# First experts of a two-layer attention and expert kernel: both products as three float32r products of parts, with W1 loaded and split in the first attention

## The edit

W1 and b1 are loaded at the start of the first attention, into an arena whose space the second attention uses later for two of its tensors. In the last row of that attention ScalarE rounds W1 to a high part in float32r and VectorE subtracts to make the low part, in eight pieces each. W2 is split in the same way at the start of the first experts, between the work of the first two tiles. Each product becomes three float32r matmuls; x and h are split per tile, and b1 is added by ScalarE together with the relu after the transpose, in four pieces of 128 columns. Tiles go in slots: in slot t TensorE does the hidden product of tile t, the output product of tile t-2, the transposes of h of tile t and of x of tile t+2. The gather takes its indices straight from the route's table. Wk is centred after the fourth tile, and Wv, Wq and Wo of the second attention are loaded in that attention's own setup. Some semaphores are merged. The core of the diff, for the new functions the lines as they stand after:

```diff
                             if u == JT:
                                 move_out(n, 0)
+                            if isinstance(n, int) and n == NB - 1 and 1 <= u <= arena.CHUNKS:
+                                high_chunk(act, arena, u - 1)
...
                                 place_keys(n, 1)
+                            if isinstance(n, int) and n == NB - 1 and 2 <= u <= arena.CHUNKS + 1:
+                                low_chunk(dve, arena, u - 2)
...
+def load_arena(sp, w, W1, b1):
+    for k in range(w.loads - 1):
+        sp.dma_start(w.w1_raw[:, k, :, :], W1[:, k * P:(k + 1) * P, :].rearrange("e p h -> p e h")).then_inc(w.w_in, 16)
+    sp.dma_start(w.b1T[:, :, :].rearrange("p e j -> p (e j)"), b1.rearrange("e (j p) -> p (e j)", p=P),
+                 allow_slow_non_contiguous=True).then_inc(w.w_in, 16)
+def high_chunk(act, w, q):
+    n = w.raw.shape[1] // w.CHUNKS
+    if q == 0:
+        act.wait_ge(w.w_in, 16 * w.loads)
+    act.copy(w.hi[:, q * n:(q + 1) * n], w.raw[:, q * n:(q + 1) * n]).then_inc(w.w_hi_ready, 1)
+def low_chunk(dve, w, q):
+    n = w.raw.shape[1] // w.CHUNKS
+    at = slice(q * n, (q + 1) * n)
+    dve.wait_ge(w.w_hi_ready, w.earlier + q + 1)
+    return dve.tensor_tensor(w.lo[:, at], w.raw[:, at], w.hi[:, at].bitcast(F32), ALU.subtract)
...
-def load_experts_0(sp, w, W1, b1, W2, E, D, H, KC, a1, Wk1):
-    for k in range(KC):
-        sp.dma_start(w.w1[:, k, :, :], W1[:, k * P:(k + 1) * P, :].rearrange("e p h -> p e h")).then_inc(w.w_in, 16)
-    sp.dma_start(w.b1_b[:, :, :].rearrange("p e h -> p (e h)"),
-                 b1.rearrange("(a e) h -> a (e h)", a=1).to_broadcast([P, E * H])).then_inc(w.w_in, 16)
-    for j in range(H // P):
-        sp.dma_start(w.w2[:, j, :, :], W2[:, j * P:(j + 1) * P, :].rearrange("e p d -> p e d")).then_inc(w.w_in, 16)
+def load_experts_0(sp, w, W2, E, D, H, KC, a1, Wk1):
+    for j in range(w.w2_raw.shape[1]):
+        sp.dma_start(w.w2_raw[:, j, :, :], W2[:, j * P:(j + 1) * P, :].rearrange("e p d -> p e d")).then_inc(w.w_in, 16)
...
-            sp.dma_start(b2_b[:, :, :].rearrange("p e h -> p (e h)"),
-                         b2.rearrange("(a e) h -> a (e h)", a=1).to_broadcast([P, E * D])).then_inc(b2_in, 16)
-            for dst, src in ((a1.wv, Wv1), (a1.wq, Wq1), (a1.wo, Wo1)):
-                sp.dma_start(dst[:], src.rearrange("(k p) n -> p k n", p=P)).then_inc(a1.w_in, 16)
+            sp.dma_start(b2_b, b2.rearrange("(a e) h -> a e h", a=1).to_broadcast([P, E, D])).then_inc(b2_in, 16)
...
+            for t in range(TILES):
+                b = t % 2
+                if t >= 2:
+                    pool.wait_ge(x_turned, t - 1)
+                pool.indirect_dma_start(xg[:, b, :], None, xn_dram,
+                                        bass.IndirectOffsetOnAxis(ap=r.token[:, t:t + 1], axis=0)
+                                        ).then_inc(gathered[b], 16)
...
+            def product(ps, a_hi, a_lo, b_hi, b_lo, start, stop):
+                pe.matmul(ps, a_hi, b_hi, start=start, stop=False)
+                pe.matmul(ps, a_hi, b_lo, start=False, stop=False)
+                return pe.matmul(ps, a_lo, b_hi, start=False, stop=stop)
             def turn_x(i, b):
                 pe.wait_ge(gathered[b], 16 * i + 16)
+                wait(pe, xT_lo_ready, i, b, -2)
                 for k in range(KC):
                     last = pe.transpose(x_ps[:, b, k * P:(k + 1) * P], xg[:, b, k * P:(k + 1) * P], ident[:])
                 last.then_inc(x_turned, 1)
+            def hidden(i, b):
+                e = expert(pe, i, b, 0)
+                wait(pe, xT_lo_ready, i, b, 0)
+                wait(pe, h_ready, i, b, -2)
+                for k in range(KC):
+                    at = slice(k * P, (k + 1) * P)
+                    last = product(h_ps[:, b, :], xT_hi[:, b, at], xT_lo[:, b, at], w1_hi[:, k, e, :], w1_lo[:, k, e, :],
+                                   k == 0, k == KC - 1)
+                last.then_inc(h_done, 1)
+            def output(i, b):
+                e = expert(pe, i, b, -2)
+                wait(pe, hT_lo_ready, i, b, -2)
+                wait(pe, y_ready, i, b, -4)
+                for j in range(HC):
+                    at = slice(j * P, (j + 1) * P)
+                    last = product(y_ps[:, b, 0:D], hT_hi[:, b, at], hT_lo[:, b, at], w2_hi[:, j, e, :], w2_lo[:, j, e, :],
+                                   j == 0, j == HC - 1)
+                last.then_inc(y_done, 1)
             def turn_h(i, b):
+                wait(pe, h_ready, i, b, 0)
+                wait(pe, relu_ready, i, b, -2, RELU)
                 for j in range(HC):
+                    at = slice(j * P, (j + 1) * P)
+                    last = pe.transpose(hT_ps[:, b, at], h_sb[:, at], ident[:])
                 last.then_inc(h_turned, 1)
+            def slot(i, b):
+                if has(i, b, 0):
+                    hidden(i, b)
+                if has(i, b, -2):
+                    output(i, b)
+                if has(i, b, 0):
+                    turn_h(i, b)
+                if has(i, b, 2):
+                    turn_x(i + 1, b)
             for b in range(2):
                 turn_x(0, b)
+            for b in range(2):
+                slot(0, b)
+            pe.wait_ge(w2_lo_ready, w.CHUNKS)
+            for b in range(2):
+                slot(1, b)
+            with pe.Fori(2, PAIRS - 1) as i:
+                for b in range(2):
+                    slot(i, b)
+            for i in (PAIRS - 1, PAIRS):
+                for b in range(2):
+                    slot(i, b)
...
+            def take_x(i, b, d):
+                wait(act, x_turned, i, b, d)
+                wait(act, h_done, i, b, d - 2)
+                act.copy(xT_hi[:, b, :], x_ps[:, b, 0:KC * P]).then_inc(xT_hi_ready, 1)
             def take_h(i, b):
+                e = expert(act, i, b, 0)
+                act.copy(b1_now[:, b, :], b1T[:, e, :]).then_inc(relu_ready, 1)
+                wait(act, h_turned, i, b, 0)
+                act.wait_ge(relu_ready, RELU * (2 * i + b) + 1)
+                wait(act, hT_lo_ready, i, b, -1)
+                for j in range(HC):
+                    at = slice(j * P, (j + 1) * P)
+                    act.activation(h_relu[:, at], hT_ps[:, b, at], ACT.Relu, bias=b1_now[:, b, j:j + 1]
+                                   ).then_inc(relu_ready, 1)
+                wait(act, relu_ready, i, b, 0, RELU)
+                wait(act, y_done, i, b, -2)
+                act.copy(hT_hi[:, b, :], h_relu[:]).then_inc(hT_hi_ready, 1)
+            def slot(i, b):
+                if has(i, b, 0):
+                    take_h(i, b)
+                if has(i, b, 2):
+                    take_x(i, b, 2)
+            for q in range(3):
+                high_chunk(act, w, q)
             for b in range(2):
+                take_x(0, b, 0)
+                high_chunk(act, w, 3 + b)
+            slot(0, 0)
+            for q in range(5, 8):
+                high_chunk(act, w, q)
+            slot(0, 1)
+            with act.Fori(1, PAIRS - 1) as i:
+                for b in range(2):
+                    slot(i, b)
+            for b in range(2):
+                slot(PAIRS - 1, b)
...
+            def copy_h(i, b):
+                wait(dve, h_done, i, b, 0)
+                wait(dve, h_turned, i, b, -1)
+                dve.tensor_copy(h_sb[:], h_ps[:, b, :]).then_inc(h_ready, 1)
+            def low_h(i, b):
+                wait(dve, hT_hi_ready, i, b, -1)
+                wait(dve, y_done, i, b, -3)
+                dve.tensor_tensor(hT_lo[:, 1 - b, :], h_relu[:], hT_hi[:, 1 - b, :].bitcast(F32), ALU.subtract
+                                  ).then_inc(hT_lo_ready, 1)
+            def add(i, b):
+                e = expert(dve, i, b, -2)
+                wait(dve, y_done, i, b, -2)
+                if not isinstance(i, int) or i >= 2:
+                    dve.wait_ge(stored[b], 16 * (i - 1))
+                dve.tensor_tensor(y_sb[:, b, :], y_ps[:, b, 0:D], b2_b[:, e, :], ALU.add).then_inc(y_ready, 1)
+            def low_x(i, b, d):
+                at = (b + d) % 2
+                wait(dve, xT_hi_ready, i, b, d)
+                dve.tensor_tensor(xT_lo[:, at, :], x_ps[:, at, 0:KC * P], xT_hi[:, at, :].bitcast(F32), ALU.subtract
+                                  ).then_inc(xT_lo_ready, 1)
+            def slot(i, b, between=()):
+                if has(i, b, 0):
+                    copy_h(i, b)
+                for q in between:
+                    low_chunk(dve, w, q).then_inc(w2_lo_ready, 1)
+                if has(i, b, -1):
+                    low_h(i, b)
+                if has(i, b, -2):
+                    add(i, b)
+                if has(i, b, 1):
+                    low_x(i, b, 1)
+            for q in range(3):
+                low_chunk(dve, w, q).then_inc(w2_lo_ready, 1)
+            low_x(0, 0, 0)
+            slot(0, 0, (3, 4))
+            slot(0, 1, (5, 6, 7))
+            dve.wait_ge(b2_in, 16)
+            for b in range(2):
```

(139 more changed lines are left out.)

133 lines of the change are left out of this document (59 added, 74 removed).

## The computation

```python
x = x + _L0_xattn_ref(_layernorm(x), ctx_1024, ctx_1024, ...)     # first attention, 16 heads of 16
x = x + _L0_ffn_ref(_layernorm(x), gate, W1, b1, W2, b2)          # first experts
x = x + _L1_xattn_ref(_layernorm(x), ctx_1024, ...)               # second attention, 16 heads of 64
x = x + _L1_ffn_ref(_layernorm(x), ...)                           # second experts
...
def _L0_ffn_ref(x, gate, W1, b1, W2, b2):      # x: 4 x 1024 tokens of 256; 8 experts, hidden 512, top 2
    raw_gate = jax.nn.softmax(jnp.einsum('btd,de->bte', x, gate), axis=-1)
    topk_scores, topk_idx = jax.lax.top_k(raw_gate, TOP_K)
    ...
    h = jax.nn.relu(jnp.einsum('btd,edh->beth', x, W1) + b1[None, :, None, :])
    expert_out = jnp.einsum('beth,ehd->betd', h, W2) + b2[None, :, None, :]
    out = jnp.einsum('bte,betd->btd', gate_topk, expert_out)
    return out
```

## The kernel as it stood

| | us |
|---|---|
| measured, median of 3 runs | 1495.93 (1494.6 to 1499.55) |
| profiled execution | 1480.61 |
| its span | 1478.9 |
| TensorE busy (matmul) | 1245.4 (84%) |
| VectorE busy | 805.6 (54%) |
| ScalarE busy | 605.2 (41%) |
| GpSimd busy | 549.8 (37%) |

### Profiler output for the unedited kernel

One profiled execution on the slowest core, in us unless ns is written; L12 is line 12 of the kernel. 1 busy time (PEld: TensorE's weight loads), 2 busy tenths in 40 slices (PEclk: granted clock), 3 DMA queues, 4 the chain that ended last, 5 costly groups with the idle time before them and its releaser, 6 DMA issues. The chain is left out here.

```text
span 1478.9 us, 22023 instructions
## 1 busy us (share of the span) xinstructions
PE 1245.4 (84%) x6723; PEld 958.4 (65%) x6724; DVE 805.6 (54%) x1606; ACT 605.2 (41%) x1150; POOL 549.8 (37%) x626
## 2 busy tenths in 40 slices
PE   5889897239999999986689999999998339999996
PEld 3234344226666666643478888888887229989996
DVE  4685755642222222244467777877765356666662
ACT  2433332002112112133356666666665206666562
POOL 2110100012222222231577777787766223323311
PEclk9998988559999999999699999999999659999998
DMA  5000001931221122200001111111111424433300
GB/s 163 4 1 29 28 1 44 326 128 61 61 64 60 61 64 60 57 12 15 29 18 52 43 54 54 55 54 48 48 38 40 176 73 168 144 107 109 113 14 7
DMA packets 71624, 99.04 MB, mean 67 GB/s; under 512 B 13787, under 2 KB 58459, under 8 KB 71167
## 3 DMA queue, kind: packets, MB, share of 16 engines
q1 hardware_dynamic: 59071, 65.71, 13.3%
q0 software_dynamic: 11648, 32.14, 7.3%
q10 hardware_dynamic: 832, 0.26, 0.1%
HBM read 67.74 MB, written 31.46 MB: 67 GB/s over the span
## 5 line engine op out<-in xcount | busy, mean ns | idle before, releaser
L1503 POOL TENSOR_TENSOR a1m_rstd<-a1m_var,a1m_power 128x18 f32<-128x18 f32 x39 | 126.6, 3247 | 87.0 <-DVE a1m_var L1806 87.0
L1127 ACT ACTIVATE e_hT<-e_hT_ps 128x512 f32<-128x512 f32 x72 | 43.2, 600 | 248.2 <-PE e_hT_ps L1083 248.1
L1605 PE MATMUL a_y_ps<-a_vwo,a1m_eT 128*128 128x256 f32 x640 | 144.5, 381 | 0.0
L1105 PE MATMUL e_y_ps<-e_w,e_hT 128*128 x576 | 133.3, 384 | 0.0
L1091 PE MATMUL e_h_ps<-e_w,e_xT 128*128 x288 | 131.5, 600 | 0.9 <-ACT e_xT L1121 0.9
L1605 PEld LDWEIGHTS a_y_ps<-a_vwo,a1m_eT 128*128 128x128 f32 x640 | 120.0, 191 | 15.2
L1105 PEld LDWEIGHTS e_y_ps<-e_w,e_hT 128*128 128x128 f32 x576 | 106.5, 190 | 15.1
L1157 DVE TENSOR_TENSOR e_y<-e_y_ps,e_b_b 128x256 f32<-128x256 f32 x72 | 30.6, 425 | 143.6 <-PE e_y_ps L1105 143.6
L2022 PE MATMUL e_y_ps<-e_w_hi,e_hT_hi 128*128 128x256 f32 x320 | 92.5, 289 | 12.8 <-DVE e_hT_lo L2153 12.8
L2000 POOL DMA_INDIRECT out_dram<-e_y,e_target x40 | 42.9, 1072 | 162.3 <-DVE e_y L2172 162.3
L1151 DVE TENSOR_TENSOR e_h<-e_h_ps,e_b_b 128x512 f32<-128x512 f32 x72 | 49.8, 692 | 96.4 <-PE e_h_ps L1091 96.4
(11 more groups left out here) (276 smaller groups left out, 3046.6 us busy)
## 6 DMA issues: line engine op xcount, KB each, us to landing
x_sb<-in_L_ffn_w_dram SPq DMA_DIRECT2D x16, 1024.0 KB
y_scratch<-e_y SPq DMA_DIRECT2D x72, 128.0 KB, 1.8
xn_scratch<-a0m_xn SPq DMA_DIRECT2D x4, 1024.0 KB, 4.5
e_w<-in_L_ffn_W_dram SPq DMA_DIRECT2D x2, 2048.0 KB, 10.4
e_w<-in_L_ffn_W_dram SPq DMA_DIRECT2D x4, 1024.0 KB, 15.4
xm_scratch<-a1m_xn SPq DMA_DIRECT2D x32, 128.0 KB, 1.7
xm_scratch<-x_sb SPq DMA_DIRECT2D x32, 128.0 KB
out_dram<-x_sb SPq DMA_DIRECT2D x32, 128.0 KB
```

The lines of the kernel that those rows point to most:

```text
L1105: last = pe.matmul(y_ps[:, b, 0:D], hT[:, b, j * P:(j + 1) * P], w2[:, j, es[b], :], start=(j == 0), stop=(j == HC - 1))
L1503: pool.tensor_tensor(rstd[:, b, :], var[:, b, :], power[:], ALU.pow).then_inc(rstd_ready, 1)
L1605: last = pe.matmul(y_ps[:, t % 2, 0:D], eT[:, j, :], vwo[:, n, j, :], start=(j == 0), stop=(j == JT - 1))
```

## On the chip

Slower: a run takes 1.1% more time than it did.

The change made the kernel slower: 1511.45 us (median of 4 runs, 1507.72 to 1516.1) against 1495.26 us (4 runs, 1490.21 to 1499.55), a ratio of 1.0111 with a 95% interval of 1.0068 to 1.0154.

A forecast was written before the change was run, and what follows sets the result against it. The prediction took the first experts' loop through TensorE and VectorE as the bound, 4.05 us a tile. It summed 17 - 7 - 3 to about 8 us faster: 1488 us, 8 in 10 between 1466 and 1508.

The forecast's parts named there:

- TensorE's work per tile becomes smaller: First experts: three products of parts need 2.8 us of TensorE a tile, against about 3.4 for two float32 products.
- the 3.6 of the sum: First experts: TensorE's own time a tile with the transposes, some 3.6 us, a pace the prediction did not expect to reach.
- VectorE closes the loop at 4.05 us a tile: First experts: next hidden product waits for low part of x, behind the add of b2 and output product; 4.05 us.
- the 17 us: First experts: gain over the 68 tiles of the steady loop at 0.25 us each, 17 us.
- its own way to the other side: First experts: handovers cost 0.05 to 0.1 us more each, tile 4.3 us or over, about 1504 us; slower by over 0.3%: 0.25.
- Added work in the first experts: First tiles and drain: split of W2, centring of Wk and the drain of two tiles cost about 7 us.
- Splitting W1 in the first attention: Last row of the first attention: splitting W1 there adds another 3 us.
- The later loads of Wv, Wq and Wo: Second attention: these loads should be in before they are needed; no cost was given.
- The prediction's own sum, 17 - 7 - 3: Whole kernel: loop gain 17 us, less 7 in the first experts and 3 in the first attention, given as about 8 faster.

## Review

### Why the prediction was wrong

The prediction was 1488 us, 8 us faster, with a range of 1466 to 1508; the kernel took 1511.45 us against 1495.26.

**The main cause.** The three cheaper products save TensorE time, but the slot's order gives it back. VectorE makes the next tile's low part of x behind the add of b2, the add waits for TensorE's output product, and TensorE's next hidden product waits for that low part. A tile took 4.27 us after the change, as it did before (a pair every 8.53 us). With this one VectorE instruction moved ahead, and everything else as changed, a tile took 3.97 us and the kernel 1486.87 us, 24.6 us less than the changed kernel and under the 1493.95 us of the kernel before beside it. The loop won nothing, so what the change made longer elsewhere showed in full: 4.7 us in the last row of the first attention, 6.4 us in that attention's tail and 4.7 us in the first experts.

**TensorE's work per tile becomes smaller: right in direction.** The distances read from the second experts held: 0.12 us for 256 columns, and 0.23 us for 512. But the first of the six products of a hidden layer takes 0.33 us to the next, so that the hidden product takes 1.49 us and not 1.35. And with nothing left to wait for on VectorE, TensorE's own slot is 3.97 us, not the 3.6 of the sum. The longer hidden product is 0.14 us of that, and a wait of 0.35 us in every second slot, for nothing that the profile shows, is another 0.18 us on average.

**VectorE closes the loop at 4.05 us a tile: the mechanism right, the size wrong.** This is the step that failed. The chain was named in the right order, but it measured 1.49 (hidden) + 1.43 (output) + 0.42 (to the add) + 0.34 (add to low part of x) + 0.41 + 0.15 (to the next hidden product) = 4.24 us; 4.31 in every second slot. The sum had left out the last handover and the slow first product, 0.29 us together. The pace to beat was smaller, too: 4.27 us a tile in the steady loop, while the 4.30 that the 17 us were counted from is a mean with a first pair of 10.48 us. So the margin was 0.22 us a tile and not 0.25, and a loop of 4.27 us used it up: the term of 17 us measured 0. This is the time a tile that the prediction gave for its own way to the other side (4.3 us or over, 1504 us in all), but not its reason: the handovers that it had counted did not cost more, one was missing, and so was the slow first product.

**Added work in the first experts: 7 us expected, 4.7 found.** From the first gather to the next setup the stage took 331.4 us against 326.6 and 326.8, and none of this lies in the steady loop. The first product came 8 us earlier (first gather to first hidden product 6.3 us against 14.1), the first six tiles took 9.0 us longer (36.57 against 27.54), and the last two tiles and the drain 3.7 us longer (15.12 against 11.45). The centring of Wk alone is 4.2 us of it, since leaving it out gave 327.1 us. That the net came out near the forecast is partly luck: the earlier first product hid more than half of what was lost.

**Splitting W1 in the first attention: 3 us expected, 4.7 found in the row; a longer tail, 6.4 us, had no term in the sum.** The last row of the attention took 42.7 us against 38.0 in both traces of before. With the split on GpSimd the row was 38.0 us again, so the pieces on ScalarE and VectorE cost 4.7 us; how much is due to which of the two was not separated. The tail behind the row, up to the route's first matmul, was also longer, 51.9 against 45.5 us, with the same instructions but for one piece of the split (1.2 us of VectorE) at its start. The timeline shows the low clock in it: the products of the gate's logits, before and then after, where the granted clock was 0.50 (1.2 GHz) throughout:

```profile
258.53 4.09 PE L481 MATMUL a_work<-a0m_gate,a0m_x2T 128*128 128x8 f32 x32
```

```profile
271.18 6.97 PE L484 MATMUL a_work<-a0m_gate,a0m_x2T 128*128 128x8 f32 x32
```

and windows over the tail, first before, then after; the third number from the end is TensorE's mean granted clock, 0.74 and 0.63:

```profile
229.00:275.00 46.00, 25.26 (x139) 20.90 (x138) 21.23 (x70) 6.75 (x12) 1.38 (x12) 0.74 0.37 131
```

```profile
238.00:290.00 52.00, 31.41 (x140) 25.50 (x137) 22.35 (x71) 6.91 (x12) 1.38 (x12) 0.63 0.33 107
```

Two traces of before have 45.5 us, three with all the pieces in the row 51.9 to 52.1, and one with only ScalarE's there 48.6. But the tail was also 51.2 us with the whole split on GpSimd, where the last row was undisturbed, though the row ahead of it was not, and 46.8 us when the next x was made first as well. So the longer tail follows the granted clock; what brings the clock down there is not shown, and the prediction had not foreseen it at all.

**The later loads of Wv, Wq and Wo cost nothing that shows.** The setup of the second attention up to the first scores took 99.7 us after the change, but 90.4 in a run with the same late loads, and 89.7 and 98.6 in two executions of the unchanged kernel. That length follows the granted clock of the single execution.

**The sum.** 4.7 (row) + 6.4 (tail) + 4.7 (first experts) = 15.8 us, against 16.2 measured between the medians. The agreement is closer than the evidence: it leaves out the first three rows of the attention and the setup of the second, whose lengths differ by up to 9.5 and 11.1 us between executions with the same instructions there. (The prediction's own sum, 17 - 7 - 3, gives 7 us and not 8.)

### What to carry to other kernels

When an engine at 100% is relieved, the new pace is set by the slowest loop through the other engines: write it out handover by handover, with the last one back to the start, before counting the saving. In an in-order queue, put first what the bottleneck engine waits for next (here the next tile's operand) and last what waits for the bottleneck (the add): here the same instructions in another order were worth 24.6 us. Preparation that is "moved to an earlier stage" is free only if it holds up nothing on the path there (here it cost 4.7 us in a row of 38.0), and moving it to an idle engine can cost more than it frees if that engine holds up a busy one (here 19.0 us against 4.7).

### What the runs showed of the hardware

GpSimd's work stopped some of VectorE's instructions. With the split of W1 on GpSimd, VectorE's timeline in the burst shows arithmetic on 128x8 values:

```profile
172.45 0.17 DVE L71 TENSOR_TENSOR a_var<-a_tmp 128x8 f32<-128x8 f32 x1
172.53 2.32 DVE L72 TENSOR_SCALAR a_mv<-a_mv 128x8 f32<-128x8 f32 x1
```

and GpSimd's at the same time:

```profile
172.47 2.36 POOL L984 TENSOR_TENSOR arena_lo<-arena,arena_hi 128x1024 fp32r<-128x1024 f32 x1
174.78 1.05 POOL L977 CAST arena_hi<-arena 128x1024 fp32r<-128x1024 f32 x1
```

An instruction that takes 0.17 us elsewhere took 2.32 us when it began 0.06 us behind a subtraction of 2.36 us, and ended with it. Four normalising instructions on 256 columns took 0.40, 2.42, 1.12 and 2.50 us in that burst, and 0.41 elsewhere. The whole burst of 27 us made the first three rows 19.0 us longer than in the changed kernel. Not every instruction was held up: with only the subtractions on GpSimd, an addition on VectorE that reads PSUM and began 0.11 us behind a subtraction took its usual 0.69 us. GpSimd itself lost little, as its subtractions took 2.34 to 2.47 us. The Trainium skill, page "SBUF — State Buffer", section "Who interferes with whom", says that the two engines share a pair of SBUF ports, that VectorE's `tensor_scalar` can enter modes that need it, and that whoever issues first has the pair for the whole instruction while the other fully blocks; the `TENSOR_SCALAR` of 2.32 us agrees with it.

The granted clock of TensorE differs between executions of one kernel, with the same instructions: the setup of the second attention ran at a mean of 0.87 in one execution of the kernel before and 0.78 in another, 8.9 us apart in length. One trace from each side would have put 10 us of that on the change.
